# GpSimd waits after every chunk for seven of its eight gathers, in place of one wait per tile for the last chunk's eight

## The chip, the cores and the metric

The kernel runs on one core of a Trainium2 chip. The metric is the device time of one execution in microseconds (us); less is better. A profile of one execution comes with it, and "the span" is the time from its first instruction to its last.

## What is computed

Two graph layers over 12,500 nodes of 64 features and 400,000 edges that are sorted by destination. The change lies in the first. Cut to what matters:

```
gauss  = exp(sum(-0.5 * (attr[:, None] - mu)**2 / (eps + sigma**2), -1))    # edge x 3
xj     = x[src] @ g                                                         # gather of source rows
msg    = einsum('eko,ek->eo', xj.reshape(E, 3, 64), gauss)
aggr   = segment_sum(msg, dst) / max(count(dst), 1)
x      = layernorm(x + silu(aggr + x @ root_w + bias + x))                  # layer 0
for layer 1, twice:  nbr = segment_mean(h[src], dst);  h = h @ W_self + nbr @ W_neigh + b
x      = layernorm(x + h)
```

## The kernel before

The edges are cut into 98 tiles of 32 batches, a batch being 128 edges (one to a partition). A tile's 32 batches are four chunks of eight. An edge tile goes through two things in one loop. One is layer 0: for each batch GpSimd (POOL) issues one indirect DMA (line 503) that fetches 128 rows of `x` (64 floats each, 32 KB in all) into `gath`; ScalarE (ACT, line 550, three instructions to a batch, four batches of a chunk) and VectorE (DVE, line 1321, the other four) scale the rows by the three Gaussian weights into `wgath`; DVE makes a one-hot matrix of the destinations (line 1338); TensorE (PE, line 804) multiplies the two and DVE adds the sums into `acc`. The other is the counting of (source, destination) pairs for layer 1: DVE makes one-hot rows (lines 1276, 1278, 1405, 1406), PE multiplies them (829, 823), ACT evicts the counts to `stage` (589), and SyncE (SP) stores a tile's counts, 3136 KB, to HBM (line 416). When all tiles are done, the "dense" stage reads the counts back twice and multiplies (line 978).

`gath` has two slots of a tile each, so GpSimd may run up to eight chunks ahead of the engines that use the rows. What holds GpSimd is written out by hand with semaphores:

- `a_idx[s]`: the tile's list of row numbers has been loaded (SP, line 363). SP issues that load for tile q+3 behind its wait for DVE's end of tile q and for the landing of all gathers of tile q+1 (line 412), and behind it the store of tile q's counts (line 416).
- `a_wg`, `a_wgd`: ACT and DVE have used the rows that lay in the chunk's place.
- `a_g[s][u]`: each gather adds 16 to its chunk's semaphore when it has landed. ACT (line 583) waits for it before it uses a chunk and tells DVE through `a_land`; SP waits for it as said. GpSimd itself waits for it behind the fourth chunk of a tile alone: until all eight of that chunk have landed, no gather of the next tile is issued.

```
for u in range(U):                         # U = 4 chunks
    pool.wait_ge(a_wg, ...);  pool.wait_ge(a_wgd, ...)
    for b in range(CB):                    # CB = 8 gathers
        pool.indirect_dma_start(...).then_inc(a_g[s][u], 16)
    if u == U - 1:
        pool.wait_ge(a_g[s][u], 16 * CB * (i + 1))
```

Of the kernel before, what the change touches and what calls it, by code (L numbers as in the profile page):

```python
# [26 lines left out]
U = 4  # L27
CB = KB // U
# [37 lines left out]
def gnn_kernel(nc, x, src, dst, attr, g, mu, sigma, root_w, bias, w_self1, w_neigh1, b1,  # L66
# [18 lines left out]
    with ExitStack() as ctx:  # L85
# [3 lines left out]
        def sem(name):  # L89
            return ctx.enter_context(nc.semaphore(name))  # L90
# [163 lines left out]
        s_tick = [sem(f"s_tick{k}") for k in range(5)]  # L254

        a_idx = [sem(f"a_idx{s}") for s in range(2)]
        a_col = sem("a_col")
        a_g = [[sem(f"a_g{s}{u}") for u in range(U)] for s in range(2)]
        a_wg = sem("a_wg")
        a_wgd = sem("a_wgd")  # L260
        a_land = sem("a_land")
# [67 lines left out]
        def done_dve(n):  # L329
            return sum(not on_act(m) for m in range(n + 1))  # L330

        FIX = {n: f for f, n in enumerate(sorted({n for _, n in PARTS}))}
        assert len(FIX) == 2
        MU_DONE, ID_DONE, H_DONE = 1, 4, 7
# [10 lines left out]
        def _(sp):  # L345
# [15 lines left out]
            def load_idx(q):  # L361
                at = ORDER[q] * KB
                sp.dma_start(idx[:, q % 2, :], idx_d[:, at:at + KB]).then_inc(a_idx[q % 2], 16)

            def load_cols(q):
                s, at = q % 2, ORDER[q] * KB
                sp.wait_ge(a_col, q * 32 + 1)
                sp.dma_start(cols[:, s], cols_d.rearrange("f p b -> p f b")[:, :, at:at + KB]).then_inc(a_col, 16)
                sp.dma_start(tab[0:1, s * TW_:(s + 1) * TW_], tab_d[ORDER[q]:ORDER[q] + 1, :]).then_inc(a_col, 16)
# [23 lines left out]
            for q in range(2):  # L393
                load_cols(q)
            for u in range(U):
                sp.wait_ge(a_g[0][u], 16 * CB)
            load_idx(2)

            def tile_of(c, t):
                return c.rearrange("t p h n -> p t h n")[:, bass.ds(t, 1)]  # L400
# [3 lines left out]
            for q in range(NT):  # L404
                part = max(k for k, (base, _) in enumerate(PARTS) if ORDER[q] >= base)
                sp.wait_ge(a_bnd, q + 1)
                if q + 2 < NT:
                    sp.wait_ge(a_list, q + 1)
                    load_cols(q + 2)
                if q + 1 < NT:  # L410
                    for u in range(U):
                        sp.wait_ge(a_g[1 - q % 2][u], 16 * CB * ((q + 1) // 2 + 1))
                if q + 3 < NT:
                    load_idx(q + 3)
                sp.wait_ge(a_evac, q * NU + (NU + 2))
                sp.dma_start(tile_of(count[part][0], ORDER[q] - PARTS[part][0]), stage[:, q % 2, None, 0:NT, :]).then_inc(a_st[q % 2], 16)
# [58 lines left out]
        @block.gpsimd  # L475
        def _(pool):
            pool.iota(iota[:], [[1, P]], base=0, channel_multiplier=0, allow_small_or_imprecise_dtypes=True).then_inc(s_const, 1)
            pool.wait_ge(s_const, 1)
            pool.iota(pidx[:], [[1, 1]], base=0, channel_multiplier=1, allow_small_or_imprecise_dtypes=True).then_inc(s_const, 1)
            pool.wait_ge(s_const, 2)  # L480
            pool.iota(iperm[:], [[1, NT], [NT, W]], base=0, channel_multiplier=0, allow_small_or_imprecise_dtypes=True).then_inc(s_const, 1)
            pool.wait_ge(s_const, 3)
            pool.iota(tile128[:], [[P, NT]], base=0, channel_multiplier=0, allow_small_or_imprecise_dtypes=True).then_inc(s_const, 1)
            pool.wait_ge(s_const, 4)
            pool.iota(tile_g[:], [[-GW * JW, NT]], base=0, channel_multiplier=0, allow_small_or_imprecise_dtypes=True).then_inc(s_const, 1)
            pool.wait_ge(s_const, 5)
            pool.iota(win_g[:], [[-GW, JW]], base=0, channel_multiplier=0, allow_small_or_imprecise_dtypes=True).then_inc(s_const, 1)


            pool.wait_ge(s_v, H_DONE)  # L490
            pool.wait_ge(s_src, 16)
            pool.sem_inc(a_wg, 2 * U)
            pool.sem_inc(a_wgd, 2 * U)
            with pool.Fori(0, NT // 2, 1) as i:
                for s in range(2):
                    pool.wait_ge(a_idx[s], 16 * (i + 1))
                    for u in range(U):
                        pool.wait_ge(a_wg, 2 * U * i + (U * s + u + 1))
                        pool.sem_inc(s_tick[1], 1)
                        pool.wait_ge(a_wgd, 2 * U * i + (U * s + u + 1))  # L500
                        pool.sem_inc(s_tick[1], 1)
                        for b in range(CB):
                            pool.indirect_dma_start(  # L503
                                out=gath[:, s, u * CB + b, :], out_offset=None, in_=x,
                                in_offset=bass.IndirectOffsetOnAxis(ap=idx[:, s, u * CB + b:u * CB + b + 1], axis=0),
                            ).then_inc(a_g[s][u], 16)
                        if u == U - 1:
                            pool.wait_ge(a_g[s][u], 16 * CB * (i + 1))
                            pool.sem_inc(s_tick[1], 1)


        @block.scalar
        def _(act):
# [31 lines left out]
            def rows(s, u, v):  # L545

                for b in range(sum(ROWS[:v]), sum(ROWS[:v + 1])):
                    bb = u * CB + b
                    for k in range(K):
                        ins = act.activation(wgath[:, u % 2, b, k * D:(k + 1) * D], gath[:, s, bb, :], ACT.Copy,  # L550
                                             scale=cols[:, s, 1 + k, bb:bb + 1])
                    if b == RB - 1:
                        ins.then_inc(a_wg, 1)
# [3 lines left out]
            def copied(m, s, part=None):  # L557
                if not part:
                    act.wait_ge(a_mrg, m * 8 + 2)
                    act.sem_inc(s_tick[2], 1)  # L560
                    act.load(places, tab[0:1, s * TW_:s * TW_ + T_B0])
                for j in range(JW) if part is None else range(8 * part, 8 * part + 8):
                    v = act.snap(places[T_WIN + j // 3], min_val=0, max_val=(1 << 24) - 1)
                    at = nc.s_assert_within(act.snap(v // PO ** (j % 3) % PO, min_val=0, max_val=AT2), 0, AT2,
                                            skip_runtime_bounds_check_because="the tables hold places of two columns")
                    ins = act.copy(both[:, :, j], gm[:, bass.ds(at, 2)])
                if part is None or part == 3:
                    ins.then_inc(a_mrg, 1)

            def windows(i, s, last=False, merged=None, m=None):  # L570
                act.wait_ge(a_st[s], 16 * i + 1)
                act.sem_inc(s_tick[2], 1)
                for u in range(U):
                    ahead = u < U - 1 or not last
                    s2, u2 = (s, u + 1) if u < U - 1 else (1 - s, 0)
                    i2 = i if (u < U - 1 or s == 0) else i + 1
                    if ahead:

                        act.wait_ge(a_chunk, 2 * U * i + (U * s + u + 2))
                        act.sem_inc(s_tick[2], 1)  # L580
                        if u2 == 0:
                            act.wait_ge(a_col, 64 * i2 + (32 * s2 + 33))
                            act.sem_inc(s_tick[2], 1)
                        act.wait_ge(a_g[s2][u2], 16 * CB * (i2 + 1))
                        act.sem_inc(a_land, 1)
                    for jj in range(4):
                        j = 4 * u + jj
                        act.wait_ge(a_used, 2 * NU * i + (s * NU + j + RU + 1))
                        act.copy(stage[:, s, :, j * 2 * W:(j + 1) * 2 * W].rearrange("p h (w n) -> p w h n", w=2),  # L589
                                 pu[j % 3][:, :, 0:CW].rearrange("p w (h n) -> p w h n", n=W)).then_inc(a_evac, 1)  # L590
                        if ahead:
                            rows(s2, u2, jj)
                        if merged == "run" and j == NU - 4:
                            copied(m, 1 - s)
                        if merged == "parts" and 7 <= j < 11:
                            copied(m, 1 - s, j - 7)

            act.wait_ge(a_ones, 1)
            act.wait_ge(a_col, 33)
            act.wait_ge(a_g[0][0], 16 * CB)  # L600
            act.sem_inc(a_land, 1)
            for v in range(4):
                rows(0, 0, v)
# [38 lines left out]
            for c in range(25):  # L642
                s, n = c % 2, min(4, NT - 4 * c)
# [1130 lines left out]
```

## Time and profile before

| what | us |
|---|---|
| median of three runs (lowest, highest) | 7261.82 (7254.62, 7267.13) |
| the profiled execution: its time | 7262.93 |
| its span | 7261.1 |
| POOL busy, in 3136 gathers | 3408.5 |
| tile loop's gathers: first, last start | 61.7, 5251.6 |

The profiled execution is 1.1 us above the median; 1.8 us of it lie outside the span. POOL's busy time is the time in which it makes the descriptors of a gather; the data land later. "issue" as a releaser means that the engine waited for nothing that the profile names: with a gather it is either the step from one to the next (0.30 us) or a wait in GpSimd's sequencer.

### The profile page before, as it was taken

What the parts mean: (1) busy time and instruction counts of PE and PEld (TensorE: products, weight loads), DVE (VectorE), ACT (ScalarE), POOL (GpSimd) and SP (SyncE); (2) the same over time, 40 slices, a digit from 0 to 9 for tenths busy, and PEclk for the clock granted to TensorE, in tenths of its full rate; (3) what the DMA queues carried; (4) which work ended last, traced back from release to release, by engine and by line L of the source; (5) the groups of instructions that cost most, each with busy time, mean ns of one, the idle gap of its engine ahead of it and who ended that gap; (6) DMA issues with size and microseconds to landing.
All of it is one profiled execution on the core that took longest, in us unless ns stands there. A gap on an engine that the chain in (4) does not pass through costs nothing.

```text
span 7261.1 us, 141917 instructions
## 1 busy us (share of the span) xinstructions
PE 4945.7 (68%) x35195; PEld 3960.7 (55%) x35196; DVE 4365.9 (60%) x15089; ACT 2698.1 (37%) x8317; POOL 3410.6 (47%) x3146
## 2 busy tenths in 40 slices
PE   1566666666666655666666655665545999999999
PEld 1223444444444443444444444444435999999999
DVE  5667787778777777777777766666634222222222
ACT  3113555555555444455544555555511000000000
POOL 5013666677676666677777777777600000000000
PEclk9657888888888877888887888888856999999999
DMA  3001222332222222232222333333312999999998
GB/s 75 29 24 49 95 77 95 95 96 78 94 88 84 94 74 73 93 95 94 94 92 80 94 95 95 95 95 95 89 50 94 383 381 381 381 369 384 386 385 341
DMA packets 258332, 1082.60 MB, mean 149 GB/s; under 512 B 140102, under 2 KB 144230, under 8 KB 194406
## 3 DMA queue, kind: packets, MB, share of 16 engines
q1 hardware_dynamic: 142806, 968.66, 34.3%
q0 software_dynamic: 100352, 102.96, 7.8%
q10 hardware_dynamic: 14902, 8.11, 0.5%
q8 instruction: 78, 1.28, 0.1%
q14 instruction: 194, 1.59, 0.1%
HBM read 751.67 MB, written 327.81 MB: 149 GB/s over the span
## 4 chain that ended last, share of the span: by engine, by line
PE 40%; DVE 20%; issue 14%; DVEq 10%; POOL 10%; ACT 4%; DMA 2%; ACTq 0%; SPq 0%; POOLq 0%
PE pw L978 22%; POOL rE L503 10%; PE pw L804 9%; DVE rE L1278 5%; PE pw L829 3%; DVEq L1311 3%; DVEq L1487 2%; DVE rE L1338 2%; PE pw L776 2%; DVE rE L1276 2%; ACT rE L550 2%; DVE rE L1406 1%; ACT rB L589 1%; PE pw L945 1%; DVE rE L1405 1%
## 5 line engine op out<-in xcount | busy, mean ns | idle before, releaser
L503 POOL DMA_INDIRECT rE<-in_x,idx x3136 | 3408.5, 1087 | 1841.4 <-issue 1767.9
L804 PE MATMUL pw<-rE 128*128 128x193 f32 x7824 | 1682.3, 376 | 866.0 <-DVE rE L1338 813.3
L589 ACT CAST rB<-pw 128x792 bf16<-128x792 f32 x1568 | 1257.4, 813 | 2527.6 <-PE pw L829 1152.4
L804 PEld LDWEIGHTS pw<-rE 128*128 128x128 f32 x7824 | 1532.3, 221 | 1067.7 <-DVE rE L1338 989.7
L550 ACT ACTIVATE rE<-rE,cols 128x64 f32<-128x64 f32 x4704 | 1255.2, 345 | 8.2 <-DMA tab<-tab_d 8.2
L829 PE MATMUL pw<-rE 128*128 128x396 f16 x3840 | 805.2, 357 | 493.5 <-DVE rE L1278 445.9
L1278 DVE TENSOR_SCALAR rE<-iperm,gr 128x392 f16<-128x392 f16 x3840 | 1058.0, 317 | 0.1
L829 PEld LDWEIGHTS pw<-rE 128*128 128x128 f16 x3840 | 368.9, 103 | 868.9 <-DVE rE L1278 527.3
L978 PE MATMUL pw<-rE,rA 128*128 128x192 bf16 x9604 | 809.8, 246 | 0.1
L978 PE MATMUL pw<-rB,rA 128*128 128x192 bf16 x9604 | 809.7, 246 | 0.2 <-issue 0.2
L978 PEld LDWEIGHTS pw<-rE,rA 128*128 128x128 bf16 x9604 | 790.0, 98 | 1.5
L978 PEld LDWEIGHTS pw<-rB,rA 128*128 128x128 bf16 x9604 | 789.8, 98 | 1.6 <-issue 0.3
L823 PE MATMUL pw<-rE 128*128 128x396 f16 x1600 | 377.9, 355 | 343.3 <-ACT rB L589 210.1
L673 ACT COPY gcol<-pw 128x128 f32<-128x128 f32 x196 | 52.0, 265 | 1491.7 <-PE pw L986 1490.7
L1338 DVE TENSOR_TENSOR rE<-iota,local 128x1024 f32<-128x1024 f32 x489 | 593.9, 1214 | 0.0
L1276 DVE TENSOR_TENSOR rE<-iota,lr 128x256 f16<-128x256 f16 x1920 | 546.2, 284 | 70.3 <-PE pw L829 25.8
L1406 DVE TENSOR_SCALAR rE<-iperm,wf 128x392 f16<-128x392 f16 x1600 | 544.2, 340 | 0.0
L1405 DVE TENSOR_SCALAR rE<-iota_h,wf 128x128 f16<-128x128 f16 x1600 | 402.1, 251 | 178.5 <-issue 143.5
L776 PE MATMUL pw<-rE 128*128 x822 | 305.4, 476 | 220.2 <-DVE rE L1271 128.1
L823 PEld LDWEIGHTS pw<-rE 128*128 128x128 f16 x1600 | 137.4, 100 | 525.0 <-issue 235.2
L1258 DVE TENSOR_TENSOR rA<-pw,rA 128x193 f32 x491 | 173.6, 354 | 411.1 <-PE pw L804 406.0
L1321 DVE TENSOR_TENSOR rE<-rE,cols 128x768 f32 (+1 forms) x392 | 372.4, 950 | 53.7 <-DVE wbase L1429 38.5
(257 smaller groups left out, 2623.7 us busy)
## 6 DMA issues: line engine op xcount, KB each, us to landing
rA<-count SPq DMA_DIRECT2D x392, 1568.0 KB, 8.5
count<-rB SPq DMA_DIRECT2D x98, 3136.0 KB
rE<-in_x,idx POOLq DMA_INDIRECT x3136
cols<-cols_d SPq DMA_DIRECT2D x98, 64.0 KB
cols_d<-rA SPq DMA_DIRECT2D x3, 1568.0 KB, 5.2
rA<-in_edge_attr ACTq DMA_DIRECT2D x1, 4608.0 KB
out<-gcol ACTq DMA_DIRECT2D x97, 32.0 KB, 5.9
count<-rB SPq DMA_DIRECT2D x8, 224.0 KB, 2.0
```

The costliest lines, as they stand in the source:

```text
L503: pool.indirect_dma_start(out=gath[:, s, u * CB + b, :], out_offset=None, in_=x, in_offset=bass.IndirectOffsetOnAxis(ap=idx[:, s, u * CB + ...
L550: ins = act.activation(wgath[:, u % 2, b, k * D:(k + 1) * D], gath[:, s, bb, :], ACT.Copy, scale=cols[:, s, 1 + k, bb:bb + 1])
L589: act.copy(stage[:, s, :, j * 2 * W:(j + 1) * 2 * W].rearrange("p h (w n) -> p w h n", w=2), pu[j % 3][:, :, 0:CW].rearrange("p w (h n) -> ...
L804: ins = pe.matmul(sums[side][:, 0:AW], onehot[:, side, bb, :], wgath[:, side, bb, :], start=(bb == 0), stop=(bb == CB - 1))
L823: ins = pe.matmul(pu[n % 3][:, w, 0:CW], lo_flat[:, r, w, :], comp[:, r, w, :], start=True, stop=True)
L829: ins = pe.matmul(pu[n % 3][:, w, 0:CW], lo1h[:, r, :, b], comp[:, r, b, :], start=(p == b == 0), stop=(p == pairs_w - 1 and b == 1))
L978: ins = pe.matmul(pb[s][:, 0:TW], ring[:, s, hi, :], table[:, hi].rearrange("p c d -> p (c d)"), start=False, stop=False, skip_group_check ...
L1276: V.tensor_tensor(lo1h[:, r], iota_2[:], lr[:, None, bass.ds(even, 2)].broadcast_to([P, P, 2]), ALU.is_equal)
L1278: ins = V.tensor_scalar(comp[:, r, h, 0:GW], iperm[:], float(GW * j), gr[:, bass.ds(at + h, 1)], ALU.add, ALU.is_equal)
L1338: V.tensor_tensor(onehot[:, side], iota[:, None, :].broadcast_to([P, CB, P]), local[:, :, None].broadcast_to([P, CB, P]), ALU.is_equal).th ...
L1405: V.tensor_scalar(lo_flat[:, r, w, :], iota_h[:], parts[:, 1, j:j + 1], None, ALU.is_equal)
L1406: ins = V.tensor_scalar(comp[:, r, w, 0:GW], iperm[:], parts[:, 0, j:j + 1], None, ALU.is_equal)
```

## The change

GpSimd now waits behind each of the four chunks, and for seven of its eight gathers: the eighth counts on a semaphore of its own, `a_gl[s][u]`. Whoever needs the whole chunk (ACT, SP) waits for both semaphores.

```
+        a_gl = [[sem(f"a_gl{s}{u}") for u in range(U)] for s in range(2)]
...
                 for u in range(U):
-                        sp.wait_ge(a_g[1 - q % 2][u], 16 * CB * ((q + 1) // 2 + 1))
+                        sp.wait_ge(a_g[1 - q % 2][u], 16 * (CB - 1) * ((q + 1) // 2 + 1))
+                        sp.wait_ge(a_gl[1 - q % 2][u], 16 * ((q + 1) // 2 + 1))
...
-                            ).then_inc(a_g[s][u], 16)
-                        if u == U - 1:
-                            pool.wait_ge(a_g[s][u], 16 * CB * (i + 1))
-                            pool.sem_inc(s_tick[1], 1)
+                            ).then_inc(a_g[s][u] if b < CB - 1 else a_gl[s][u], 16)
+                        pool.wait_ge(a_g[s][u], 16 * (CB - 1) * (i + 1))
+                        pool.sem_inc(s_tick[1], 1)
...
-                        act.wait_ge(a_g[s2][u2], 16 * CB * (i2 + 1))
+                        act.wait_ge(a_g[s2][u2], 16 * (CB - 1) * (i2 + 1))
+                        act.wait_ge(a_gl[s2][u2], 16 * (i2 + 1))
```

The start-up waits of SP and ACT on the first chunks change in the same way. No instruction that computes or moves data is added, removed or moved.

POOL's program before, from the third chunk of an even tile to the first of the odd one. The only landing it waits for is that of chunk 3 (`a_g03`), together with the next tile's row numbers.

```order
L503 DMA rE<-in_x,idx 128x64 [waits a_wg,a_wgd]
L503 DMA rE<-in_x,idx 128x64 x7
L498 REGISTER_ALU
L503 DMA rE<-in_x,idx 128x64 [waits a_wg,a_wgd]
L503 DMA rE<-in_x,idx 128x64 x7
L508 REGISTER_ALU
L498 REGISTER_ALU [waits a_g03,a_idx1]
```

The same stretch of POOL's program in the changed kernel (line 506 is the gather now).

```order
L501 REGISTER_ALU [waits a_g01]
L506 DMA rE<-in_x,idx 128x64 [waits a_wg,a_wgd]
L506 DMA rE<-in_x,idx 128x64 x7
L501 REGISTER_ALU [waits a_g02]
L506 DMA rE<-in_x,idx 128x64 [waits a_wg,a_wgd]
L506 DMA rE<-in_x,idx 128x64 x7
L501 REGISTER_ALU [waits a_g03,a_idx1]
```

Behind every group of eight gathers there is now a wait on that chunk's own semaphore, ahead of the first gather of the next; before, chunks 1 to 3 followed with no wait for a landing.

SP's program before, over one tile; the wait ahead of the load of row numbers holds back the store of the counts behind it.

```order
L368 DMA cols<-cols_d 128x4x32 [waits a_col,a_list,a_bnd]
L369 DMA tab<-tab_d 1x85
L363 DMA idx<-idx_d 128x32 [waits a_g12,a_g13,a_g11,a_g10]
L416 DMA count<-rB 128x12544 [waits a_evac]
L368 DMA cols<-cols_d 128x4x32 [waits a_col,a_list,a_bnd]
```

The same place of SP in the changed kernel (line 419 stores the counts).

```order
L369 DMA cols<-cols_d 128x4x32 [waits a_col,a_list,a_bnd]
L370 DMA tab<-tab_d 1x85
L364 DMA idx<-idx_d 128x32 [waits a_g12,a_gl12,a_gl11,a_g13,a_g11,a_gl13,a_gl10,a_g10]
L419 DMA count<-rB 128x12544 [waits a_evac]
L369 DMA cols<-cols_d 128x4x32 [waits a_col,a_list,a_bnd]
```

Nothing has moved there: SP waits for the same 32 landings, in eight waits for four.

## Rows read from the trace of the kernel before

**Rows 1.** The page: the span; the gathers' group: busy us, mean ns, idle before.
```profile
span 7261.1 us, 141917 instructions
...
L503 POOL DMA_INDIRECT rE<-in_x,idx x3136 | 3408.5, 1087 | 1841.4 <-issue 1767.9
```

**Rows 2.** Windows, the gathers alone: stretch, its us, POOL busy (count), clock, DMA.
```profile
861.00:2636.50 1775.50, 1234.11 (x1152) 0.87 0.29 89
2636.50:3123.60 487.10, 310.80 (x288) 0.77 0.26 80
3123.60:3612.60 489.00, 363.29 (x320) 0.85 0.29 89
3612.60:5253.20 1640.60, 1204.05 (x1120) 0.82 0.30 93
```

**Rows 3.** Waits in 3660 to 5208 us: total us, times, longest; ACT's, then SP's.
```profile
ACT rB L589 <- DMA rE<-in_x,idx: 309.8, 68, 8.7
...
SPq L412 <- DMA rE<-in_x,idx: 670.3, 65, 14.5
```

**Rows 4.** Windows from 0: gathers issued (POOL, line 503) up to a moment.
```profile
0.00:1457.00 1457.00, 712.43 (x642) 0.80 0.22 67
...
0.00:3075.40 3075.40, 1805.29 (x1664) 0.82 0.25 77
```

**Rows 5.** The same moments: ACT's scalings of rows (line 550), twelve to a chunk.
```profile
0.00:1457.00 1457.00, 243.67 (x914) 0.80 0.22 67
...
0.00:3075.40 3075.40, 646.17 (x2421) 0.82 0.25 77
```

**Rows 6.** POOL's timeline at two tile borders: start, us; idle before in brackets.
```profile
4415.41 0.99 POOL L503 DMA_INDIRECT rE<-in_x,idx  x1 [0.30 <-issue]
4419.70 0.94 POOL L503 DMA_INDIRECT rE<-in_x,idx  x1 [3.30 <-issue]
...
4465.52 1.14 POOL L503 DMA_INDIRECT rE<-in_x,idx  x1 [2.97 <-issue]
...
4474.55 0.94 POOL L503 DMA_INDIRECT rE<-in_x,idx  x1 [0.30 <-issue]
```

**Rows 7.** Chain in order of time, from the landing wait's end to the gather.
```profile
4417.99 0.07 issue
...
4418.65 1.06 issue
4419.70 0.94 POOL rE L503
```

**Rows 8.** SP's timeline at the same borders; windows there (last: DMA share, GB/s).
```profile
4418.41 0.43 SPq L416 DMA_DIRECT2D count<-rB  x1
...
4464.52 0.43 SPq L416 DMA_DIRECT2D count<-rB  x1
...
4420.00:4427.00 7.00, 4.99 (x29) 3.90 (x28) 5.92 (x21) 4.64 (x25) 5.48 (x6) 1.00 1.01 406
4427.00:4429.00 2.00, 0.86 (x5) 0.51 (x4) 2.00 (x7) 1.88 (x11) 1.70 (x2) 1.00 0.33 82
```

**Rows 9.** An early tile border: POOL's timeline, then SP's.
```profile
952.91 1.23 POOL L503 DMA_INDIRECT rE<-in_x,idx  x1 [0.30 <-issue]
962.57 0.94 POOL L503 DMA_INDIRECT rE<-in_x,idx  x1 [8.43 <-issue]
...
951.18 0.33 SPq L363 DMA_DIRECT2D idx<-idx_d  x1
951.55 0.43 SPq L416 DMA_DIRECT2D count<-rB  x1
```

**Rows 10.** A border that waited for row numbers: POOL's timeline, then SP's.
```profile
3026.25 1.07 POOL L503 DMA_INDIRECT rE<-in_x,idx  x1 [9.92 <-issue]
...
3023.25 0.33 SPq L363 DMA_DIRECT2D idx<-idx_d  x1
```

**Rows 11.** The gathers by line, last stretch: duration ns min/median/max, first and last start.
```profile
L503 POOL DMA_INDIRECT rE<-in_x,idx x1120: 940/947/2075, 3612.7 to 5251.6; - x187
```

More of the change, by code:

```diff
@@ L395, in _ @@
             for u in range(U):
-                sp.wait_ge(a_g[0][u], 16 * CB)
+                sp.wait_ge(a_g[0][u], 16 * (CB - 1))
+                sp.wait_ge(a_gl[0][u], 16)
             load_idx(2)
@@ L599, in _ @@
             act.wait_ge(a_col, 33)
-            act.wait_ge(a_g[0][0], 16 * CB)
+            act.wait_ge(a_g[0][0], 16 * (CB - 1))
+            act.wait_ge(a_gl[0][0], 16)
             act.sem_inc(a_land, 1)
```

## The prediction, made before the changed kernel ran

> **What bounds the kernel now.** The page gives the span and says little of the bound: GpSimd is busy for 3408.5 of 7261.1 us [rows 1], which looks like slack. But its gathers all lie before 5253 us; the 2008 us behind (the dense stage) hold none and are left as they are. So I cut the tile loop into stretches that begin and end with a tile, and looked at what GpSimd does between gathers. The first eight tiles I leave out: GpSimd there waits tens of us for the tile before.
>
> In the last stretch 1120 gathers, 35 tiles, are busy for 1204.05 of 1640.6 us [rows 2]. The idle rest, 436.6, is 12.47 a tile. One step from gather to gather leaves 0.30 us idle, and a tile's border, where the landing is waited for, 2.97 or 3.30, by turns (with the loop's branch the longer) [rows 6]: 31 x 0.30 + 3.13 = 12.43. So nothing but its own border ever holds GpSimd there: it works back to back, at 46.9 us a tile. In nearly the same time ACT waits 68 times for a gather to land, 309.8 us, and SP 65 times, 670.3 us [rows 3]. These 35 tiles are bound by GpSimd.
>
> The stretch before it, ten tiles, has 125.7 us idle, 12.57 a tile: back to back too, though nobody waits yet. GpSimd starts it with a lead that is used up on the way: at 3075.4 us it had issued 1664 / 8 = 208 chunks and ACT had scaled 2421 / 12 = 201.75, 6.25 chunks of lead [rows 4, 5]. The 36 tiles from 861 to 2636.5 have 541.4 us idle, 15.0 a tile, 2.6 over the floor of 12.43, and the nine behind them 176.3, 19.6 a tile, 7.2 over [rows 2]. There GpSimd waits for places or for row numbers [rows 10]; but the lead is thin at times: at 1457 us 80.25 chunks against 76.2, four chunks.
>
> **The change, part by part.** A border's price first. At 4415.41 the last gather of a tile starts, and it ends at 4416.40. GpSimd's wait has passed at 4417.99, 1.59 us later, and the next gather starts at 4419.70, 1.71 later still, 1.06 of it in the last step from sequencer to engine [rows 6, 7]. So a border is made of a landing and of a restart; in the steps inside a chunk the sequencer runs ahead and neither shows.
>
> The Trainium skill prices the landing lower: DMA: Bandwidth & Descriptors, section Anatomy of one DMA, gives about 2.0 us and the bytes over 436e3 for a DMA of GpSimd's, which for 32 KB is 2.08 us as an estimate. Here it is 4417.99 - 4415.41 = 2.58 us, and the measurement decides. By the page each new border would be 0.5 us shorter, and the first sum below 45 x 1.0 = 45 us, a time of 7308.
>
> *The new waits.* Behind the waiting instruction stand the next chunk's eight gathers, and ACT, DVE, PE and SP wait for these. The seventh gather is one step earlier than the eighth, 0.30 + 1.075 (1204.05 / 1120) = 1.38 us. So the new border, counted from the eighth's end, is a tile's border less 1.38. No row shows such a wait inside a tile; the nearest is the border without the loop's branch, 2.97, which gives 1.59 in place of 0.30: +1.29, three times a tile. Its bounds: 0, if landing and restart all hide behind the eighth gather, and 2.67, if none does. I take 1.29, because the sequence of waits is the same as at that border, and nothing but one gather lies in between.
>
> *The border that gets shorter.* 3.13 becomes 1.75: -1.38 a tile. Together +2.49 a tile in the last 35, +87 us. In the ten tiles ahead a gather takes 363.29 / 320 = 1.135, and the same sum gives +2.25 a tile, +23. GpSimd works back to back over all 45 and nothing hides it: **+110**.
>
> *The counts' store.* SP stores 3136 KB once a tile. Issued at 4418.41, it fills the DMA engines to 1.00 until about 4427.5 [rows 8]. A landing that falls into it waits. At an early border the store was issued at 951.55 and the last gather ended at 954.14; the next started 8.43 us later, 5.3 over the usual border. The row numbers were not the reason: asked for at 951.18, and elsewhere they let the gather go 3.0 us after that [rows 9, 10]. From store and tail I take a stretch of 8.7 us in a tile of 49 and a mean delay of half of it, 4.4: one border costs 8.7 / 49 x 4.4 = 0.8 a tile, and four cost 3.1: +2.3, wherever store and gathers run free of each other. In the ten tiles that is **+23**. In the last 35 they are locked: the store is issued when the tile's last gather has landed, at 4464.52; it is over by 4473.6, and the next chunk's seventh gather ends at 4475.49 [rows 6, 8]. With the border 1.38 shorter it will end at 4474.1, half a us behind the store. I count nothing; if that cover goes, it is about 1 us a tile, 35 in all.
>
> *The tiles up to 52.* The cost is 2.4 + 2.3 = 4.7 a tile. Against 2.6 us free, 36 tiles lose 76 us of lead. The lead to lose is its chunks less the one that must have landed: 3.1 to 5.3 chunks of 12.3 us, 38 to 65 us; I take 45, and the other **+31** show at once. In the nine slow tiles 7.2 - 4.7 = 2.5 a tile come back, 22 of the 45; the **+23** still missing are due when the lead runs out in the next ten.
>
> *The waits of SP and ACT.* Four more a tile on each; a wait that is already met takes GpSimd's sequencer some 0.1 us (4417.99 to 4418.65 holds several, with the loop's branch) [rows 7]. Neither engine is the bound: nothing.
>
> Sum: 110 + 23 + 31 + 23 = 187 on the profiled execution's 7262.9: 7450 us, 2.6% over; the median is 1.1 lower, which I leave.
>
> **The rivals.** *Only the back-to-back tiles pay.* The lead absorbs everything up to tile 52 and the store hits few landings. For it: 2.6 and 7.2 us free a tile against 2.4. Against it: rows 9 are no rare case if four borders offer themselves. 110 us: 7373.
>
> *The store hits in the last tiles too.* The half us of cover is lost to SP's four added waits or a faster chunk, or the lock is lost and the stretch runs free: up to 3.1 us a tile more, 35 x 3.1 = 109 over the forecast, 7559. Against it: the store starts behind the same landing that starts the tile.
>
> *Faster: the gathers get shorter.* A gather takes 0.94 us at best, 2.08 at worst, 1.075 in the mean [rows 11, 2]; something stretches it. If the waits moved the gathers to where it doesn't, all at 0.95, a tile would save 32 x 0.125 = 4.0 and pay 3 x 1.42 - 1.25 = 3.0: -1.0 over 45 tiles, 7218. It decides from a mean below 0.98. For it: the spread. Against it: GpSimd would be idle for some 15 us of a 49 us tile instead of 12.5 of 47, too little to miss a load that is there all along. What the load is the rows don't say. The Trainium skill names one: by SBUF — State Buffer, section Who interferes with whom, a VectorE instruction in a two-port mode locks GpSimd out while it writes descriptors. The spread fits that, and no row here proves it.
>
> *Faster: the restart hides.* The eighth gather would have to cover landing and restart, 2.97 us from the seventh's end. It would take an eighth gather of some 2.4 us; the longest is 2.08. Then three borders cost nothing and the fourth is 1.38 shorter: -62, 7201.
>
> *No change.* Three borders must cost what the fourth gains, 0.46 each instead of 1.29: 7263. Only a restart 0.8 us shorter than at the tile's border would do that.
>
> **How the numbers follow.** Forecast 0.62, only the back-to-back tiles 0.18, the store everywhere 0.10, the two faster ones 0.04 and 0.02, no change 0.04. A change of under 0.2% (15 us) can hardly be told from none in this kernel. So slower 0.90, the same 0.04, faster 0.06. The range must leave out no more than 2 in 10: it begins a little under the 7373 and ends near the 7559, 7358 to 7545. The forecast's own is 7400 to 7510.
>
> **What would show it.** GpSimd's idle time ahead of a chunk's first gather: some 1.6 us behind chunks 1 to 3 and 1.6 to 2.0 at a tile's border, in the last tiles nearly without exception; a tile there 49.4 us long in place of 46.9. ACT's and SP's waits for gathers longer and from an earlier tile on. Single idle times of 4 to 9 us in the tiles up to 62. The dense stage as long as before. Wrong would be: chunk borders that stay at 0.30; a gather's mean below 1.0; in the last tiles borders of 4 us and more.

## The result, and the profile after

The changed kernel takes 7369.73 us (median of seven runs, 7363.2 to 7376.34) against 7262.82 for the kernel before on the same chip (eight runs, 7251.72 to 7267.13). The ratio is 1.015, its 95% interval 1.0139 to 1.0162: slower by 107 us or 1.5%. The forecast was 7450; the direction held, and the time lies near the low end of the range and almost on the rival "only the back-to-back tiles pay" (7373). The profiled execution took 7370.72, 107.8 more than that of before.

The page of the changed kernel: the span, and the gathers' group (busy us, mean ns, idle before). Beside [rows 1] GpSimd is busy for 35 us less and idle for 145 more.

```profile
span 7368.9 us, 142483 instructions
...
L506 POOL DMA_INDIRECT rE<-in_x,idx x3136 | 3373.8, 1076 | 1986.4 <-issue 1891.9
```

Windows of the changed kernel, the gathers alone, cut at the same tiles as [rows 2], the first stretch in two (tiles 8 to 18, 19 to 43, 44 to 52, 53 to 62, 63 to 97): stretch, its us, POOL busy (count), clock, DMA share, GB/s. A gather that lies on a cut counts on both sides of it.

```profile
870.50:1441.00 570.50, 379.85 (x352) 0.84 0.27 85
1441.00:2683.60 1242.60, 855.73 (x800) 0.86 0.28 88
2683.60:3148.30 464.70, 311.87 (x288) 0.78 0.27 84
3148.30:3645.30 497.00, 350.27 (x321) 0.83 0.28 87
3645.30:5363.40 1718.10, 1184.68 (x1120) 0.81 0.29 89
```

Set against [rows 2], these rows say where the time went. GpSimd starts tile 8 9.5 us late (870.5 for 861.0). The 36 tiles behind take 570.5 + 1242.6 = 1813.1 for 1775.5, so that it is 47 late at tile 44. The nine slow tiles take 464.7 for 487.1 and give 22 back. The ten tiles take 8.0 more, the last 35 take 77.5 more. Together 110 at the last gather; the dense stage behind it takes 2005.5 for 2008.1.

Windows of the changed kernel from 0: gathers issued (first two), ACT's scalings (last two), at tile 19 and at the moment of [rows 4, 5].

```profile
0.00:1441.00 1441.00, 671.25 (x608) 0.73 0.22 65
0.00:3075.40 3075.40, 1787.57 (x1651) 0.79 0.25 77
...
0.00:1441.00 1441.00, 237.91 (x893) 0.73 0.22 65
0.00:3075.40 3075.40, 648.00 (x2428) 0.79 0.25 77
```

At 1441 us GpSimd has issued 608 / 8 = 76 chunks and ACT has scaled 893 / 12 = 74.4: a lead of 1.6 chunks, where the kernel before had four at 1457 us. It stays so: counted from the trace at the starts of tiles 19 to 43, the lead is 1.6 chunks in the mean (1.0 to 2.25), and 5.9 (4.2 to 6.25) in the kernel before. Yet at 3075.4 ACT stands at 2428 scalings, seven more than in [rows 5]. GpSimd has lost time up to here, ACT none.

GpSimd's timeline in the last tiles, the gathers that follow a chunk's or a tile's border, as in [rows 6]; one step inside a chunk stands among them (start, us, idle before in brackets).

```profile
4483.20 1.01 POOL L506 DMA_INDIRECT rE<-in_x,idx  x1 [1.95 <-issue]
...
4493.00 0.94 POOL L506 DMA_INDIRECT rE<-in_x,idx  x1 [0.31 <-issue]
4495.53 0.94 POOL L506 DMA_INDIRECT rE<-in_x,idx  x1 [1.59 <-issue]
...
4506.77 1.14 POOL L506 DMA_INDIRECT rE<-in_x,idx  x1 [1.56 <-issue]
...
4519.45 1.36 POOL L506 DMA_INDIRECT rE<-in_x,idx  x1 [1.61 <-issue]
...
4531.42 0.94 POOL L506 DMA_INDIRECT rE<-in_x,idx  x1 [1.66 <-issue]
```

The chain of the changed kernel through the first of these chunk borders, as in [rows 7] (start, us, what).

```profile
4491.73 2.48 DMA rE<-in_x,idx
4494.21 0.02 issue
...
4494.51 1.02 issue
4495.53 0.94 POOL rE L506
```

Read the two together. The seventh gather starts at 4491.73 and has landed at 4494.21; the eighth starts at 4493.00 and is done at 4493.94; the next chunk's first starts at 4495.53, 1.32 us behind the landing, 1.02 of that in the last step. So 1.59 us idle where 0.30 stood before. The border that got shorter is 1.66 and 1.95 for 2.97 and 3.30. In the mean of the last 35 tiles, GpSimd is idle for 1.67 us at a tile's border and for 2.01, 1.59 and 1.48 behind the first three chunks.

ACT's and SP's waits for gathers in 3660 to 5314 us, as in [rows 3] (total us, times, longest); SP has two lines now, for the seven and for the eighth.

```profile
ACT rB L592 <- DMA rE<-in_x,idx: 479.6, 104, 7.1
...
SPq L414 <- DMA rE<-in_x,idx: 714.2, 67, 13.3
SPq L415 <- DMA rE<-in_x,idx: 101.7, 67, 13.4
```

SP's timeline: the stores of two tiles' counts, at the tile borders above, as in [rows 8].

```profile
4483.22 0.42 SPq L419 DMA_DIRECT2D count<-rB  x1
...
4531.65 0.42 SPq L419 DMA_DIRECT2D count<-rB  x1
```

The store still starts behind the tile's last landing: within 0.3 us of the next tile's first gather. Now this holds from much earlier on. In tiles 19 to 43 of the changed kernel all 25 stores start within 1 us of a tile's first gather, in tiles 8 to 18 four of eleven; in the kernel before none of these 36 does. An early border, as in [rows 9], now inside a tile: GpSimd's timeline, then SP's.

```profile
1108.93 1.08 POOL L506 DMA_INDIRECT rE<-in_x,idx  x1 [8.03 <-issue]
...
1098.26 0.42 SPq L419 DMA_DIRECT2D count<-rB  x1
```

The chunk's last gather ends at 1100.90, 2.6 us behind the store's issue, and the next chunk's first starts 8.03 us later, 6.4 over the usual border.

The gathers by line in the last 35 tiles, as in [rows 11] (duration ns min/median/max), and the time from a gather's start to its landing, which the trace tells for 213 of the 1120.

```profile
L506 POOL DMA_INDIRECT rE<-in_x,idx x1120: 938/947/2007, 3645.3 to 5362.4; - x187
...
DMA to landing us min/median/max: 2.3/2.5/5.8
```

### The profile page after: what moved, and what is told of

It is laid out like the page before. It is cut to its first block, busy times and chain, and to the rows that moved or that the text cites. A ratio compares the mean times of both kernels' runs of the same rounds, so it can differ in the third digit from the quotient of the medians.

```text
span 7368.9 us, 142483 instructions
## 1 busy us (share of the span) xinstructions
PE 4987.3 (68%) x35195; PEld 3976.5 (54%) x35196; DVE 4374.9 (59%) x15089; ACT 2697.8 (37%) x8317; POOL 3375.9 (46%) x3146
## 3 DMA queue, kind: packets, MB, share of 16 engines
q14 instruction: 245, 2.01, 0.1%
## 4 chain that ended last, share of the span: by engine, by line
PE 35%; POOL 16%; DVE 16%; issue 15%; DVEq 7%; DMA 6%; ACT 4%; SPq 0%; ACTq 0%; POOLq 0%
PE pw L982 22%; POOL rE L506 16%; PE pw L808 6%; DMA rE<-in_x,idx 5%; DVE rE L1282 4%; PE pw L833 2%; PE pw L780 2%; DVEq L1315 2%; DVE rE L1280 2%; DVEq L1491 1%; ACT rE L552 1%; DVE rE L1342 1%; DVE rE L1410 1%; PE pw L949 1%; ACT rB L592 1%
## 5 line engine op out<-in xcount | busy, mean ns | idle before, releaser
L506 POOL DMA_INDIRECT rE<-in_x,idx x3136 | 3373.8, 1076 | 1986.4 <-issue 1891.9
L833 PE MATMUL pw<-rE 128*128 128x396 f16 x3840 | 825.8, 362 | 556.5 <-DVE rE L1282 389.8
L827 PE MATMUL pw<-rE 128*128 128x396 f16 x1600 | 384.6, 357 | 386.5 <-ACT rB L592 250.0
L1409 DVE TENSOR_SCALAR rE<-iota_h,wf 128x128 f16<-128x128 f16 x1600 | 400.3, 250 | 177.2 <-issue 146.7
```

Of the source, the lines that this page charges most:

```text
L506: pool.indirect_dma_start(out=gath[:, s, u * CB + b, :], out_offset=None, in_=x, in_offset=bass.IndirectOffsetOnAxis(ap=idx[:, s, u * CB + ...
L827: ins = pe.matmul(pu[n % 3][:, w, 0:CW], lo_flat[:, r, w, :], comp[:, r, w, :], start=True, stop=True)
L833: ins = pe.matmul(pu[n % 3][:, w, 0:CW], lo1h[:, r, :, b], comp[:, r, b, :], start=(p == b == 0), stop=(p == pairs_w - 1 and b == 1))
```

## The experiments

Eleven kernels ran, e1 to e11. The cuts of code are against the changed kernel where nothing else is said, and leave out what follows from them (the counts that SP and ACT wait for); ratios are to the kernel before on the same chip, with their 95% interval.

**How many landings, and where (e1 to e4).** The first four change only what GpSimd waits for: for seven at the tile's border alone, for all eight behind each chunk, for six, for none.

```
e1:                        if u == U - 1:
                               pool.wait_ge(a_g[s][u], 16 * (CB - 1) * (i + 1))
e2:                        pool.wait_ge(a_g[s][u], 16 * (CB - 1) * (i + 1))
+                          pool.wait_ge(a_gl[s][u], 16 * (i + 1))
e3: -  .then_inc(a_g[s][u] if b < CB - 1 else a_gl[s][u], 16)
    +  .then_inc(a_g[s][u] if b < CB - 2 else a_gl[s][u], 16)   (and the counts that are waited for)
e4: -                      pool.wait_ge(a_g[s][u], 16 * (CB - 1) * (i + 1))
```

> Only half of the change: one wait a tile, behind the fourth chunk, for its first seven gathers; no wait behind chunks 1 to 3. Theory A (a border costs landing and restart, less 1.38 us for each gather that is issued behind the one waited for): idle at the tile's border 1.6 to 2.0 us instead of 2.97 and 3.30, chunk borders 0.30, and 1.38 us less for each of the 45 last tiles: 7200, no less than 7180. Rival B (GpSimd's gain is eaten since ACT, DVE and PE need some 46 us a tile themselves): the border is shorter, but GpSimd waits for its places instead, and the time stays above 7240.

Measured 7216.59 us, ratio 0.9944 (0.9927 to 0.9961): 17 us over theory A's 7200, and below the 7240 of rival B. Windows of this kernel (gathers of the last 35 tiles):

```profile
3595.40:5182.60 1587.20, 1200.27 (x1120) 0.84 0.31 96
```

Its GpSimd timeline at a tile's border, at a chunk's, and at the next tile's:

```profile
4380.55 0.94 POOL L506 DMA_INDIRECT rE<-in_x,idx  x1 [1.94 <-issue]
...
4391.52 0.95 POOL L506 DMA_INDIRECT rE<-in_x,idx  x1 [0.31 <-issue]
...
4425.43 0.94 POOL L506 DMA_INDIRECT rE<-in_x,idx  x1 [1.37 <-ACT rE L553]
```

Its waits in 3650 to 5140 us:

```profile
PEld pw L809 <- DVE rE L1343: 389.0, 150, 5.7
ACT rB L593 <- PE pw L828: 377.5, 75, 13.7
```

A tile takes 1587.2 / 35 = 45.3 for 46.9, and (436.6 - 386.9) / 35 = 1.4 of that is idle time: the shorter border gives what the sum said. GpSimd still works back to back; the row at 4425.43 names ACT, but its 1.37 is no longer than the other borders. The limit shows elsewhere: ACT now waits for TensorE and TensorE for DVE (ACT for gathers only 6 times, 21.5 us), and behind GpSimd's last gather there are 2026.2 us to the span's end, for 2008.1 before. GpSimd's last gather ends 70 us earlier than in the kernel before, and the time is 43 shorter.

> The waits behind every chunk, but for all eight gathers. Theory A: every chunk border 2.97 us (the tile's 2.97 and 3.30), three times 2.67 us a tile more than before, 8 us: 45 x 8 = 360 in the last tiles, and some 100 to 200 from the tiles ahead, whose lead is lost early: 7720 to 7830. Rival C (a wait costs its restart, whichever gather it waits for): borders of 1.6 us as in the changed kernel and its time, 7370.

Measured 7748.83, ratio 1.0671 (1.0651 to 1.0691): theory A's range, far from rival C's 7370. GpSimd's timeline, four borders in a row (the second is a tile's):

```profile
4410.15 0.95 POOL L506 DMA_INDIRECT rE<-in_x,idx  x1 [2.82 <-DVE rE L1326]
...
4424.28 1.86 POOL L506 DMA_INDIRECT rE<-in_x,idx  x1 [2.80 <-issue]
...
4438.27 0.95 POOL L506 DMA_INDIRECT rE<-in_x,idx  x1 [2.80 <-issue]
...
4450.98 1.16 POOL L506 DMA_INDIRECT rE<-in_x,idx  x1 [2.85 <-issue]
```

Now only the gather waited for covers any of it: by the changed kernel's landing (from the gather's start) and restart, 2.48 + 1.32 - 0.95 = 2.85 us idle. Waiting for one gather more makes each border 1.2 us longer, the eighth gather and its step.

> The waits behind every chunk, for six of the eight gathers. Theory A: two gathers of cover, 2.76 us, against 2.97 us of landing and restart leave 0.30 behind chunks 1 to 3 and 0.3 to 0.6 at a tile's border; the tile's border costs 2.8 us less than before and nothing is paid for it; the other engines become the bound at 45 to 46 us a tile: 7150 to 7210. Rival C (the wait itself costs some 1.3 us): borders of 1.6 us and 7370.

Measured 7247.2, ratio 0.9983 (0.9974 to 0.9993). Both missed: it is 0.2% faster than before, 37 us above the range of A, and far below rival C. GpSimd's timeline (a tile's border, the one behind the first chunk, the one behind the second):

```profile
4397.56 0.94 POOL L506 DMA_INDIRECT rE<-in_x,idx  x1 [0.71 <-issue]
...
4411.13 0.94 POOL L506 DMA_INDIRECT rE<-in_x,idx  x1 [2.06 <-issue]
4422.25 0.94 POOL L506 DMA_INDIRECT rE<-in_x,idx  x1 [0.30 <-issue]
```

SP's timeline, and windows there (busy by engine, clock, DMA share, GB/s):

```profile
4398.86 0.42 SPq L419 DMA_DIRECT2D count<-rB  x1
...
4400.00:4407.00 7.00, 5.86 (x33) 3.98 (x31) 6.86 (x27) 6.17 (x17) 5.48 (x6) 1.00 1.00 404
4407.00:4409.00 2.00, 0.53 (x3) 0.11 (x2) 2.00 (x5) 2.00 (x7) 1.70 (x2) 1.00 0.37 95
```

Two gathers behind the one waited for cover landing and restart (0.30 behind the second and third chunk). But behind the first chunk the border is 2.34 in the mean of the last 35 tiles: the sixth gather falls into the store, which fills the DMA engines until after 4407, and its landing is late. This is the lock of store and tile that the forecast spoke of; one gather earlier, the "half a us behind the store" is gone. That the store is the cause is tested below (e8).

> GpSimd waits for no landing at all. Theory A: the same as the kernel that waits for six, within 15 us, at 7150 to 7210; all borders 0.30 us unless places or row numbers are missing. Rival D (the landing wait kept too many gathers from standing in the queue): gathers grow longer, a mean above 1.15 us in the last 35 tiles, and the time is no better than 7240.

Measured 7216.57, ratio 0.9941 (0.9925 to 0.9958): 7 us above A's range, and 31 below the kernel that waits for six, where A had both within 15. Rival D falls, since the gathers did not get longer and the time is under 7240. Windows (gathers of the last 35 tiles):

```profile
3576.30:5150.00 1573.70, 1195.29 (x1120) 0.83 0.30 95
```

The mean gather is 1195.29 / 1120 = 1.067. GpSimd's last gather ends 33 us before that of the first experiment, and the time is the same: the other engines' 7217 is what is to be had from GpSimd's waits. Both kernels have the waits that the change adds to SP and ACT, so these cost nothing that shows.

**Where the 107 us arise (e5, e6).** The changed waits in tiles 0 to 43 alone, and from tile 44 on alone (the others wait for all eight at the tile's border).

```
e5: -            with pool.Fori(0, NT // 2, 1) as i:      # the changed waits
    +            with pool.Fori(0, 22, 1) as i:
    +            with pool.Fori(22, NT // 2, 1) as i:     # the waits of before
e6: the two loops the other way round
```

> The waits of the changed kernel in tiles 0 to 43; from tile 44 on one wait a tile for all eight, as before. Theory A (the first tiles only eat lead, and the slow tiles 44 to 47 give most of it back): 7263 to 7290, GpSimd some 15 us late at tile 53 at most. Rival E (the loss of lead comes due in full): each of 36 tiles pays 2.4 us, 7330 to 7350.

> One wait a tile for all eight in tiles 0 to 43, as before; from tile 44 on the waits of the changed kernel. Theory A: the whole loss lies here, 45 tiles at about 2.3 us less what shorter gathers give back: 7345 to 7375. Rival E: only a third to a half of it, 7300 to 7330.

Measured 7260.73, ratio 0.9999 (0.999 to 1.0009), 2 us under theory A's range, and 7354.01, ratio 1.0132 (1.0115 to 1.0149), within it. Windows of the kernel with the change in the first 44 tiles alone (gathers of tiles 44 to 52, 53 to 62, 63 to 97):

```profile
2674.10:3110.50 436.40, 308.48 (x288) 0.78 0.28 90
3110.50:3598.90 488.40, 363.44 (x320) 0.84 0.28 89
3598.90:5236.90 1638.00, 1203.46 (x1120) 0.83 0.30 93
```

GpSimd reaches tile 44 38 us late (2674.1 for 2636.5) and tile 53 13 early: the nine tiles take 436.4 for 487.1. From there all is as before, and so is the time. So the loss in the early tiles is a loss of lead and no more; by itself it costs nothing. Rival E, by which it comes due in full, falls in both runs.

Windows of the kernel with the change from tile 44 on alone (gathers of tiles 53 to 62, 63 to 97):

```profile
3129.70:3636.30 506.60, 353.62 (x321) 0.84 0.27 86
3636.30:5346.00 1709.70, 1181.51 (x1120) 0.81 0.28 89
```

This half has +92 of the 107. Its last gather ends 17 us before the changed kernel's (5346.0 for 5363.4), and it reaches tile 53 19 us earlier (3129.7 for 3148.3). So I take the 15 us left for the lead that the changed kernel then lacks; the intervals of the two ratios, 8 and 12 us each way, are too wide to show it by the times alone.

**The store (e7).** SP issues the tile's store ahead of its wait for the landings, so that it is no longer locked to them.

```
                     load_cols(q + 2)
+                sp.wait_ge(a_evac, q * NU + (NU + 2))
+                sp.dma_start(tile_of(...), stage[...]).then_inc(a_st[q % 2], 16)
                 if q + 1 < NT:
...
-                sp.wait_ge(a_evac, q * NU + (NU + 2))
-                sp.dma_start(tile_of(...), stage[...]).then_inc(a_st[q % 2], 16)
```

> The changed kernel with SP's store of the counts ahead of its wait for the landings, so that the store is not locked to the tile's last landing. Theory F (the changed kernel pays nothing for the store in its last 45 tiles because the store starts with the tile's first gather and is over before the first landing that GpSimd waits for): unlocked, the store meets a border in some tiles: borders of 4 to 8 us in the last 45 tiles, 1 to 3 us a tile more, 7415 to 7500. Rival G (where the store lies makes no difference, GpSimd's rows are only a few per cent of what it moves): 7360 to 7380.

Measured 7426.65, ratio 1.0227 (1.021 to 1.0244), in theory F's range. Windows of this kernel (gathers of tiles 19 to 43, 63 to 97):

```profile
1447.40:2727.30 1279.90, 848.25 (x800) 0.84 0.26 83
3695.30:5431.60 1736.30, 1173.15 (x1120) 0.80 0.28 88
```

Its timelines at a border behind a third chunk, GpSimd's and SP's:

```profile
4386.20 1.97 POOL L506 DMA_INDIRECT rE<-in_x,idx  x1 [4.07 <-issue]
...
4374.49 0.36 SPq L413 DMA_DIRECT2D count<-rB  x1
```

Idle in tiles 19 to 43: (1279.9 - 848.25) / 25 = 17.3 us a tile, against (1242.6 - 855.73) / 25 = 15.5 in the changed kernel, the same waits in both. The store off its lock costs 1.8 there. Row numbers are not the reason: in these tiles SP asks for them at least 47 us ahead of the first gather in both kernels. In the last tiles a third chunk's landing is caught, the only borders of 4 us and more there.

**Half a store (e8 to e10).** Six gathers, seven, and the kernel before, each with half of each tile's counts stored; the dense stage then reads the first half twice, so that these three kernels leave out half of the counts.

```
-  sp.dma_start(tile_of(...), stage[:, q % 2, None, 0:NT, :])
+  sp.dma_start(tile_of(...)[:, :, 0:HB, :], stage[:, q % 2, None, 0:HB, :])
...
-      bass.ds(t, 1), h * HB:(h + 1) * HB, :]
+      bass.ds(t, 1), 0:HB, :]
```

> The kernel that waits for six, with half of the counts' store: the first 49 of 98 rows of tiles are stored, and the dense stage reads these twice, so that the second half of the counts is left out. Theory H (the border of 2.3 us behind the first chunk, which the kernel that waits for six shows in its last 35 tiles, is the store's: it is still under way when the sixth gather should land): the border falls to 0.30 and the time to 7215 to 7228. Rival I (with only two gathers of cover the border is paid there for another reason, a place or the sequencer): the border stays above 2 us and the time at 7240 to 7255.

> The changed kernel with half of the counts' store, the second half of the counts left out as said there. Theory J (in the changed kernel the store costs the loop next to nothing in all, since it is locked to the gathers where GpSimd is the bound and only eats lead elsewhere): 7340 to 7365; chunk borders of 1.6 us everywhere. Rival K, the prediction's term (the store costs 2.3 us a tile wherever the two run free, 77 us of the sum): at most 7310.

> The kernel before with half of the counts' store, the second half of the counts left out as said there; the base for the two others with half a store. By every theory GpSimd still works back to back in the last 35 tiles and the store meets none of its waits there: 7245 to 7265.

Measured 7209.53 (0.9929; 0.9912 to 0.9946), 7323.3 (1.0088; 1.0068 to 1.0108) and 7243.56 (0.9976; 0.9965 to 0.9987). With six, the border behind the first chunk is 0.31 in the mean of the last 35 tiles, for 2.34: theory H's mechanism, and a time 5 us under its range. With seven, the last 35 tiles:

```profile
3612.10:5316.40 1704.30, 1190.69 (x1120) 0.81 0.21 56
```

13.8 us less than the changed kernel's 1718.1; the border behind the first chunk is 1.56 in the mean, for 2.01 with the whole store. The time falls between the ranges of J and K. The third, 1 us under its range, gives the base: with half a store the change costs 7323.3 - 7243.56 = 80 us, with all of it 107. So 27 us go with half the store, roughly: each of the ratios that this is made of is known to 8 to 15 us either way.

**Six, but not behind the first chunk (e11).** The kernel that waits for six, with `if u:` ahead of the wait, so that the border that the store catches has none.

> The kernel that waits for six, without the wait behind a tile's first chunk, the whole store. Theory H: the store is over before the next wait, so the other three waits cost nothing, and the time is that of the kernel with no wait, 7210 to 7225. Rival I: the border moves to the second chunk and the time stays at 7240 to 7255.

Measured 7220.23, ratio 0.9948 (0.9931 to 0.9964), in theory H's range: by the ratios 25 us less than with that wait. Its GpSimd timeline behind a second chunk, and SP's:

```profile
4837.01 0.94 POOL L506 DMA_INDIRECT rE<-in_x,idx  x1 [5.86 <-issue]
...
4825.92 0.43 SPq L419 DMA_DIRECT2D count<-rB  x1
```

So H is not right in all of it. The border behind the second chunk is 0.31 in the median of the last 35 tiles but 1.33 in the mean, with five of 4 to 6 us from tile 88 on: GpSimd is then three to four chunks ahead, the store no longer starts with the tile, and it catches that chunk's landing, as rival I had it. That costs lead and no time that shows. The kernel is no better than e1 and e4. These two, 0.6% faster than before and 2.0% than the changed kernel, are the fastest of those that leave nothing out.

## Why the prediction was right in sign and 80 us too high

*What bounds the kernel: right.* GpSimd works back to back in the last 35 tiles, and when its borders get 1.4 us shorter, the time falls to 7217, 43 us lower, where ACT, TensorE and DVE bound it (e1, e4). When they get longer, the time follows.

*A border's price: right.* Forecast 1.59 us inside a tile and 1.75 at its border. Measured 1.56 to 1.61 in the rows above and 1.66 (1.95 where the loop branches), and 1.59, 1.48 and 1.67 in the mean where the store stays clear. The parts were 2.58 and 1.71 (the latter with the loop's branch), and are 2.48 and 1.32 in the chain; of their sum, the gather waited for covers its own time, and each gather issued behind it its time and a step, 1.25 us. Waits for eight, seven and six gathers give 2.80, 1.59 and 0.30 us, which settles the mechanism. The Trainium skill's 2.08 us for the landing (DMA: Bandwidth & Descriptors, Anatomy of one DMA), an estimate by that page, is below each of the 213 landings that the trace shows in the last 35 tiles (2.3 the shortest, 2.5 the median), and the time by it, 7308, was too low.

*The last 35 tiles: 87 forecast, 77.5 measured.* Two things that were not in the sum have opposite signs. The idle time grew by (533.4 - 436.6) / 35 = 2.77 a tile for 2.49, +10 us, because the store's tail does catch the landing behind the first chunk: 2.01 there for 1.59. The "half a us behind the store" was too little, and half a store takes the excess away (e9). And the gathers got shorter, 1184.68 / 1120 = 1.058 for 1.075, -19 us; why, no run shows. So the fastest rival had a grain of truth; its point of decision, 0.98, was far off.

*The ten tiles: 46 forecast, 8 measured.* The borders are as priced: idle 146.7 for 125.7, +21. The store's 23 did not come, no border there was over 2.5 us, and the gathers were 13 us shorter.

*The tiles up to 52: this step failed.* "+2.3, wherever store and gathers run free of each other" has the right rate where they do: in tiles 8 to 18 GpSimd is idle for (570.5 - 379.85) / 11 = 17.3 a tile, 2.4 over the 12.43 + 2.49 = 14.9 that borders alone make. Five waits of 4.9 to 8.0 us make nearly all of the 2.4, each behind a chunk whose last gather ended 2 to 7 us after a store was issued; five are few to check a rate by. But the forecast put this on 36 tiles, and it holds for the eleven in which there is lead. When the lead is used up, GpSimd itself is nearly the bound: 32 gathers of 1.07 and 14.9 idle are 49.1 us, and in the kernel before a tile took 49.2 there. SP then waits for GpSimd's last landing, the store is locked behind the tile's border, and the remaining 25 tiles pay (15.5 - 14.9) = 0.6. So GpSimd loses the lead that there was, 47 us (45 forecast), and not 76; 38 of the 47 arise in the 36 tiles, and 9.5 in the first eight, which the forecast left out. The **+31** that were to show at once are 0 (ACT's scalings at 3075.4, and e5). The nine slow tiles gave back 22, as forecast. The 25 then missing (23 forecast) were paid; e6 shows the other side: with the whole lead at tile 44 the change costs 92.

The lock is the cause: with the store off the lock the same 25 tiles pay 2.4, (17.3 - 14.9), the rate of the early ones (e7). The forecast had seen it in the last 35 tiles, and did not ask where else it would arise once the lead was gone.

*In sum.* Forecast 187, less 31 that did not show at once, plus 2 (25 missing for 23), less 38 in the ten tiles and 10 in the last 35: 110. The dense stage takes back 2 of these. That the time equals the rival's 7373 is partly chance: the rival has the lead absorb everything up to tile 52, and 25 us come from there; shorter gathers pay for these.

*What was to be seen.* ACT's and SP's longer waits, single idle times of 4 to 8 us (but only up to tile 51, not 62), the tile of 49.1 us (49.4 forecast), the dense stage's length: all seen. What was to show it wrong was not.

## What to carry to other kernels

A wait for a landing costs its time less the work that is issued behind the thing waited for. Here that is landing and restart (3.8 us from the gather's start), less the gather's own 0.95, less one gather and its step (1.25) for each gather left out. So choose which transfer to wait for by counting how many it takes to cover that sum, and put no wait where none is needed. An engine's lead bounds what its delays can cost at once: price a loss up to the lead, and behind that ask what the rest of the kernel is then synchronised to. A big transfer hurts small ones by where it stands against the landings that are waited for, so a gather earlier or later can turn a gain into a loss.

## What the runs showed of the hardware that was not expected

- The gathers' mean depends on the waits around them: in the last 35 tiles 1.075 us before, 1.058 with the change, 1173.15 / 1120 = 1.047 with the store first, 1.041 with waits for all eight. Idle time alone does not order them: without any landing wait GpSimd is idle the least, 10.8 us a tile, and the mean is 1.067, below that of before. What stretches a gather was not tried and stays open.
- A gather that meets the 3136 KB store holds GpSimd for up to 8.0 us behind the chunk; the same store, locked behind the tile's last landing, costs some 0.4 us a tile (2.01 for 1.59 behind the first chunk, in the mean of the last 35 tiles).
- A wait that a landing ends has a restart of its own: 1.32 us from the landing to the next gather's start. With two gathers still to issue their descriptors behind the one waited for (six waited for), none of it shows: 0.30 us idle.
